# First self-attention of a decoder in 32-key column groups instead of 64-key ones

## What was changed

The products of the first self-attention are issued for four column groups of 32 outputs instead of two of 64. In exchanged tiles the order of the four groups is reversed, and the mask for them is loaded in four parts instead of two. In the second unit key tile 3 comes first, at place 0, and tile 1 follows at place 640. The last of the three products on zeros is 128 columns wide instead of 512.

```diff
 def score_pieces(tiles, places, exchanged):
     pieces = []
-    for c in range(2):
+    for c in range(4):
         begun = 0
         for k, (kt, place) in enumerate(zip(tiles, places)):
-            upper = c != (kt in exchanged)
-            lo, q0 = kt * P + upper * DH, kt * P
+            group = 3 - c if kt in exchanged else c
+            lo, q0 = kt * P + group * 32, kt * P
             while lo < S:
                 at = place + lo - q0
                 hi = min(S, lo + 512 - at % 512)
-                pieces.append((begun, c, k, lo, hi, at, kt * P + upper * DH))
+                pieces.append((begun, c, k, lo, hi, at, kt * P + group * 32))
                 begun, lo = begun + hi - lo, hi
...
-                       (self.hides[0:DH, 0:P], src["tri"][DH:P, 0, :], self.bias_in),
-                       (self.hides[DH:P, 0:P], src["tri"][0:DH, 0, :], self.bias_in)]
+                       *((self.hides[g * 32:(g + 1) * 32, 0:P], src["tri"][P - (g + 1) * 32:P - g * 32, 0, :], self.bias_in)
+                         for g in range(4))]
...
-        self.n_bias = 4 * 16
+        self.n_bias = 6 * 16
...
-    TILES = ((0, 4), (1, 3), (2, 6, 5, 7))
-    PLACES = ((0, S), (0, 896), (0, 768, S, 1408))
+    TILES = ((0, 4), (3, 1), (2, 6, 5, 7))
+    PLACES = ((0, S), (0, 640), (0, 768, S, 1408))
     EXCHANGED = (3, 4, 6, 7)
-    SLOT = (0, 1, 3, 2, 7, 5, 4, 6)
+    SLOT = (0, 2, 3, 1, 7, 5, 4, 6)
...
-                        for c in range(2):
-                            cols = slice(c * DH, (c + 1) * DH)
-                            of = (1 - c) if which == V and tok // P in EXCHANGED else c
-                            mm = pe.matmul(bank[cols, at:at + (P if which == V else hi - lo)], held[:, of * DH:(of + 1) * DH], moving,
+                        for c in range(4):
+                            cols = slice(c * 32, (c + 1) * 32)
+                            of = (3 - c) if which == V and tok // P in EXCHANGED else c
+                            mm = pe.matmul(bank[cols, at:at + (P if which == V else hi - lo)], held[:, of * 32:(of + 1) * 32], moving,
                                            start=e == 0, stop=e == DC - 1)
...
-                        mm = pe.matmul(ps_s[c * DH:(c + 1) * DH, h, at:at + hi - lo], k_t[rows, m % 2, keys:keys + DH],
+                        mm = pe.matmul(ps_s[c * 32:(c + 1) * 32, h, at:at + hi - lo], k_t[rows, m % 2, keys:keys + 32],
                                        q_t[rows, m % 2, lo:hi], start=True, stop=True)
...
-                        for h in range(2):
-                            rows = slice(h * DH, (h + 1) * DH)
-                            mm = pe.matmul(ps_o[rows, lo:hi], v_s[:, i % 2, k, rows], probs[:, i % 2, h, at:at + hi - lo],
+                        for c in range(4):
+                            rows = slice(c * 32, (c + 1) * 32)
+                            mm = pe.matmul(ps_o[rows, lo:hi], v_s[:, i % 2, k, rows], probs[:, i % 2, c // 2, at:at + hi - lo],
                                            start=j == 0, stop=last)
...
-            for i in range(3):
-                pe.matmul(ps_s[:, 0, 0:HALF], hide[:, P:2 * P], hide[:, P:P + HALF], start=True, stop=True)
+            for width in (HALF, HALF, P):
+                pe.matmul(ps_s[:, 0, 0:width], hide[:, P:2 * P], hide[:, P:P + width], start=True, stop=True)
```

## What the kernel has to compute

```python
q = jnp.einsum('bld,hdk->bhlk', source, Wq) + bq[None, :, None, :]
k = jnp.einsum('bld,hdk->bhlk', source, Wk) + bk[None, :, None, :]
v = jnp.einsum('bld,hdk->bhlk', source, Wv) + bv[None, :, None, :]
scores = jnp.einsum('bhqd,bhkd->bhqk', q, k) / math.sqrt(dk)
mask = jnp.triu(jnp.full((Ln, Ln), -jnp.inf, dtype=scores.dtype), k=1)
attn = jax.nn.softmax(scores + mask, axis=2)
out = jnp.einsum('bhqk,bhkd->bhqd', attn, v)
heads = out.transpose(0, 2, 1, 3).reshape(out.shape[0], Ln, -1)
return heads @ Wc + bc
```

## Baseline

| what | value |
|---|---|
| time, median of 3 runs | 951.76 us (951.2 to 952.57) |
| the profiled execution's own time, and its span | 952.36 us, 950.6 us |
| TensorE matmul busy | 936.5 us, 99% of the span, 6355 instructions |
| TensorE weight load busy | 598.3 us, 63%, 6370 instructions |
| VectorE busy | 597.2 us, 63% |
| ScalarE busy | 531.9 us, 56% |
| chain of waits: TensorE's share | 94% |
| of it L664, L734, L715 | 17%, 14%, 13% |
| granted TensorE clock, mean | 0.999 |

### Its profile

The page is one execution under the profiler, slowest core; times in us unless marked ns, Lnnn a source line. Parts: engine busy times, 40 slices in busy tenths (PEclk is TensorE's granted clock), DMA queues, the critical chain, the costliest instruction groups (busy, mean ns, idle before and its releaser), DMA issues.

```text
span 950.6 us, 17210 instructions
## 1 busy us (share of the span) xinstructions
PE 936.5 (99%) x6355; PEld 598.3 (63%) x6370; DVE 597.2 (63%) x1715; ACT 531.9 (56%) x1337; POOL 213.2 (22%) x376
## 2 busy tenths in 40 slices
PE   9999999999999999999999999999999899999997
PEld 4544455545444444556777777777776576878885
DVE  2566555576555556556348888888887534566766
ACT  3565665665566566555446666766665432345552
POOL 0130000000000000021224343343433211146665
PEclk9999999999999999999999999999999999999999
DMA  8410101001013100002401102110001321011100
GB/s 307 162 40 23 40 23 35 12 23 40 23 40 89 40 23 23 24 1 79 136 1 56 56 1 78 57 47 32 1 20 48 90 82 44 28 41 34 45 23 34
DMA packets 26039, 47.66 MB, mean 50 GB/s; under 512 B 2381, under 2 KB 16868, under 8 KB 25060
## 3 DMA queue, kind: packets, MB, share of 16 engines
q1 hardware_dynamic: 25956, 46.56, 14.9%
HBM read 31.87 MB, written 14.68 MB: 49 GB/s over the span
## 4 chain that ended last, share of the span: by engine, by line
PE 94%; DVE 3%; POOL 1%; ACT 1%; issue 1%; POOLq 0%
PE a_ps_s L664 17%; PE a_ps_o L734 14%; PE a_ps_s L715 13%; PE t_ps_c L1455 7%; PE t_ps_w L1435 6%; PE t_ps_a L247 5%; PE t_ps_s L2047 4%; PE t_ps_o L2066 3%; PE a_ps_o L1023 3%; PE a_ps_s L1001 3%; PE t_ps_w L1443 2%; PE t_ps_f L2085 2%; PE t_ps_x L1514 1%; PE t_ps_c L1496 1%; PE t_ps_h L1478 1%; PE t_ps_s L2055 1%
## 5 line engine op out<-in xcount | busy, mean ns | idle before, releaser
L806 ACT ACTIVATE a_probs<-a_probs,a_negmax 128x1024 f32<-128x1024 f32 (+7 forms) x256 | 195.0, 763 | 126.3 <-DVE a_negmax L859 126.3
L859 DVE CUSTOM_DVE_ANT_0 a_probs<-a_ps_s,a_hide 128x1024 f32<-128x1024 f32 (+4 forms) x160 | 126.5, 821 | 92.4 <-PE a_ps_s L715 92.4
L734 PE MATMUL a_ps_o<-a_probs,a_v_s 128*64 128x512 f32 (+3 forms) x768 | 134.4, 492 | 0.0
L715 PE MATMUL a_ps_s<-a_q_t,a_k_t 64*64 64x512 f32 (+7 forms) x1536 | 128.1, 471 | 0.0
L664 PE MATMUL a_ps_s<-a_xt,a_w 128*64 128x512 f32 (+1 forms) x520 | 115.6, 586 | 0.0
L715 PEld LDWEIGHTS a_ps_s<-a_q_t,a_k_t 64*64 64x64 f32 x1536 | 65.2, 133 | 60.9 <-issue 54.2
L734 PEld LDWEIGHTS a_ps_o<-a_probs,a_v_s 128*64 128x64 f32 x768 | 49.8, 136 | 78.0 <-issue 71.4
L664 PEld LDWEIGHTS a_ps_s<-a_xt,a_w 128*64 128x64 f32 x520 | 36.6, 137 | 64.4 <-issue 59.6
L1435 PE MATMUL t_ps_w<-k_wk,t_nt 128*128 128x390 f32 (+1 forms) x192 | 70.5, 517 | 0.1
L1602 ACT ACTIVATE t_pr<-t_ps_w,t_mx 128x78 f32<-128x78 f32 x256 | 60.1, 335 | 15.5 <-DVE t_mx L1719 15.2
L1455 PE MATMUL t_ps_c<-k_vw,t_pt 128*128 128x256 f32 x300 | 67.3, 379 | 0.0
(11 more groups left out here) (223 smaller groups left out, 1564.3 us busy)
## 6 DMA issues: line engine op xcount, KB each, us to landing
d_heads<-a_out SPq DMA_DIRECT2D x16, 512.0 KB, 2.8
t_heads<-d_heads SPq DMA_DIRECT2D x8, 1024.0 KB, 5.4
a_w<-in_a_w SPq DMA_DIRECT2D x7, 384.0 KB, 4.0
x_wkv<-in_w_t SPq DMA_DIRECT2D x2, 1024.0 KB, 10.9
t_xb<-in_x SPq DMA_DIRECT2D x8, 256.0 KB, 5.6
d_x<-t_x SPq DMA_DIRECT2D x4, 512.0 KB, 6.7
a_xb<-d_x SPq DMA_DIRECT2D x2, 1024.0 KB, 8.6
d_x<-a_x SPq DMA_DIRECT2D x16, 128.0 KB, 1.7
```

The source lines that it names most:

```text
L715: mm = pe.matmul(ps_s[c * DH:(c + 1) * DH, h, at:at + hi - lo], k_t[rows, m % 2, keys:keys + DH], q_t[rows, m % 2, lo:hi], start=True, sto ...
L734: mm = pe.matmul(ps_o[rows, lo:hi], v_s[:, i % 2, k, rows], probs[:, i % 2, h, at:at + hi - lo], start=j == 0, stop=last)
L806: nc.scalar.activation(probs[:, i % 2, h, lo:lo + n], probs[:, i % 2, h, lo:lo + n], ACT.Exp, bias=negmax[:, m % 2, j, h:h + 1], scale=-1. ...
L859: nc.vector.tensor_tensor_reduce(to, held, hidden, -1.0, 3.4e38, ALU.add, ALU.min, negmax[:, m % 2, j, h:h + 1]).then_inc(maxed, 1)
```

## Forecast, written ahead of the run

TensorE was taken to bound the stage, without gaps. 951.8 us less 3.7 (score columns) and 0.6 (start), plus 0.8 (stagger), gave 948.3 us, range 945.5 to 968.

## Measured

Run time stayed within half a per cent, down by 0.45%.

The changed kernel takes 947.98 us (median of 6 runs, 947.43 to 948.22) against 952.17 us of the kernel before (6 runs). The ratio is 0.9955, 95% interval 0.9945 to 0.9965: 4.2 us less. The profiled execution took 948.22 us, with a span of 946.4 us and a granted TensorE clock of 0.998.

A forecast was written before the change was run, and what follows sets the result against it.

The forecast's parts named there:

- the columns saved: Score products on TensorE: 128 fewer streamed columns per block, 2048 over 16 blocks, 3.7 us off 128.1 us of scores.
- The price of a column: Score products: one column costs a column group about 1.8 ns, taken from the values' projection before the change.
- The rival: Values' projection: TensorE can't issue load and matmul pairs below 35 ns, 72 us instead of 58.8; chance of slower 0.33.
- a longer stagger: Ends of TensorE phases: twice the matmuls and weight loads, allowed 0.8 us of added time.
- the weighing: Weighing of values on TensorE: keeps its columns and its time if four groups run side by side as two do.
- the narrower product on zeros: Kernel start: first projection up to 1.3 us earlier, partly at the lower matmul rate, counted as 0.6 us saved.
- the swap of tiles 3 and 1: Second unit: reordering moves only VectorE work that nobody waits for, so no time was counted.

## Afterwards

### Why the prediction was right

**The main cause: 128 fewer score columns in each block.** TensorE is busy 99% of the span and goes through scores, weighing and projections without a gap, so the forecast counted the columns saved: each of the four column groups streams 4224 queries of a block instead of 4352, worth 3.7 us over 16 blocks. The traces show 3.4 us (score phases 124.75 to 121.35 us). With products still 32 wide but the saved columns computed again, the kernel took 951.38 us, against 951.89 us of the kernel before beside it and 947.98 us of the changed one: the gain was gone. With only the scores in four groups, and weighing and projections in two (a kernel that leaves out the matching order of values and probabilities, with the same work), it took 948.25 us against 952.43 us, and the gain was there. The price of a column, 1.8 ns, was right: between the two kernels with 32-wide products the 2048 columns made 3.75 us of scores (125.10 to 121.35 us). Against it, the finer products cost 0.35 us of scores with the columns unchanged (124.75 to 125.10 us); why they do stays open.

**Twice the instructions at the same pace.** The forecast left open whether pairs of a weight load and a matmul could come every 28 ns, which no row showed. They can: 28.9 ns each in the projection of the values, 2048 pairs in 59.2 us. The rival, a floor of 35 ns that would have brought 961 us, did not come. Against the gain the forecast set 0.8 us for a longer stagger of twice the instructions at the ends of phases. In the projections and the scores such a cost is there: the projections got 0.01 to 0.02 us longer in each phase, 0.72 us in all, beside the 0.35 us of the scores. Over the whole stage it did not show: the weighing fell by 1.2 us, and the kernel with 32-wide products and the old score columns was not slower than the kernel before (951.38 against 951.89 us, a difference within the noise).

**The start.** The forecast gave 0.6 us to the narrower product on zeros. The one trace after shows 0.43 us (products and first projection together 8.87 to 8.44 us). Six traced kernels with the narrow product took 7.13 to 8.44 us there, though, and two with the wide one 8.19 and 8.87 us, so that a single pair of traces says little. With the product wide again the kernel took 947.99 us, no difference from 947.98 us, in a comparison that can't resolve 0.6 us. So this term is neither confirmed nor refuted.

**Where luck helped.** The forecast summed to 3.5 us less, and 4.2 us came. The time forecast, 948.3 us, lies nearer to the measured 947.98 us than that, because it started from 951.8 us for the kernel before, which six runs put at 952.17 us. The 1.2 us of the weighing, which had no term, made up for what the finer products cost elsewhere.

**What it missed: the swap of tiles 3 and 1.** The forecast said that it moves only VectorE's work, which nobody waits for. That holds for VectorE, but the swap also decides where the score products are cut. With the old order and 32-wide groups, products of 32, 64, 96 and 128 columns fall into the middle of the unit of tiles 1 and 3, and its scores took 2.69 instead of 2.58 us, 1.8 us over the kernel (121.35 to 123.12 us). The projection behind them kept its 3.55 us, so nothing there waited for VectorE. Without the swap, half of the scores' gain would have been lost. That the short products are the reason was argued from the code and not tested apart from the order. The forecast came out well because the diff contained it, not because the step was seen.

**What it missed: the weighing.** It was expected to keep its time and fell from 2.63 to 2.60 us a phase, 1.2 us in the traces. This stays open. It is 2.60 us wherever weighing and the projection behind it are both 32 wide, and 2.63 to 2.64 us where both are 64 wide; the mean weight load fell from 137 to 110 ns, a difference of the same size, but nothing here ties the two.

**What it did not ask: what if the shapes are mixed.** Weighing in two groups of 64 outputs beside projections in four of 32, or the other way round, cost the whole gain or more. With the weighing alone in two groups, the kernel took 954.18 us, and with the projections of q and k alone in two groups 952.07 us, both against 951.89 us of the kernel before. In that last kernel the weighing took 2.60 us ahead of a projection of its own shape and 2.72 us ahead of one of the other shape. The kernel before could have told this: its weighing took 2.63 us ahead of a projection of its own shape, and 2.73 us in the last block, ahead of 96x128 products.

### What to carry to other kernels

When a triangular product is already split by output columns, a finer split saves only the columns between the old and the new starts; count them in the longest column group, and check that pairing each tile with a reversed one keeps the groups even. Give neighbouring phases of the same row split the same width, because a boundary between 128x64 and 128x32 cost about 0.12 us here each time; four groups in the scores alone (64x32 between phases of 128x64) kept the gain. Look also at where the code cuts the products: a different order of tiles kept short ones out of the middle of a phase, and the scores took 1.8 us less with it, half as much as the columns gave.

### What the runs showed of the hardware

- Load and matmul pairs of 128x32 with 128 columns were sustained at one every 28.9 ns over the whole projection of the values, with four groups side by side, and 128x64 pairs at 57.4 ns with two. The time of that projection went by the columns and not by the number of instructions (58.8 and 59.2 us).
- A weighing phase took 2.60 us ahead of a phase of its own 128x32 shape and 2.72 us ahead of 128x64 in one trace, and 2.63 us ahead of its own 128x64 shape and 2.73 us ahead of 96x128 in another.
- The mean fp32 weight load took 190 ns for 128 outputs, 137 ns for 64 and 110 ns for 32 (128 rows).
- The first products on zeros run at the lower of TensorE's two rates (1.2 GHz) and the later matmuls at the full one (2.4 GHz): a record of 512 columns lasted 1061 ns at the start and 593 ns after the rise. The granted clock in the profile's rows reads 1.00 in both stretches.
- When the rate rises differs between executions, though the same six records lie ahead. Of six kernels with the narrow product, three began the first projection at 5.77 us and still ran part of it at the lower rate (4.30, 4.10 and 3.85 us). One began it at 5.76 us and two at 5.30 and 5.38 us, and these ran all of it at the full rate (3.44 to 3.47 us).
